# Attention outputs scaled in place by spread and turned inverse sums, with the split on GpSimd

## Chip, core and metric

One core of one Trainium2 chip. The metric is the device time of one launch, in microseconds; it is given as the median of three runs.

## What is computed

Eight graphs of 1024 nodes with 256 features. Each goes through an attention layer whose scores get a bias from the adjacency matrix, and then through a gated graph layer (aggregation by edge label, a dense layer, a gated update, a last normalisation). The change lies in the attention, of which the reference says:

```python
scores = jnp.einsum('bhqd,bhkd->bhqk', q, k) / np.sqrt(HD) + bias
attn = jax.nn.softmax(scores, axis=-1)
out = jnp.einsum('bhqk,bhkd->bhqd', attn, v)
out = out.transpose(0, 2, 1, 3).reshape(b, s, d)
x1 = residual + (out @ wo + bo)
```

with 8 heads of 32 features. The softmax's division by its row sum is done after the value product in both kernels. What changes is where and in which layout.

## The kernel before

A loop over the 8 graphs (`Fori`) holds two blocks for each: the attention layer with its feed-forward part, then the second layer together with the next graph's heads. The engines run program lists written out by hand and meet at semaphores; `Plan` (L22) gives each use of a PSUM room its number, and `full_of`, `free_of` and `unit_clear` wait for that number. PSUM has six rooms: R0 and R1 (two banks each, scores), T0 and T1 (turned probabilities), V (value product) and M (all else).

The attention is a software pipeline over 64 slots, s = 8 t + h, one for each tile t of 128 query rows and head h. In slot s TensorE does (the loop ahead of which `scores(0)` stands): `scores(s + 2)` into R0 or R1 (L1241, two matmuls); `attend` for a quarter of the value product of the unit before (L1263, 16 matmuls; a unit u is four heads, slots 4u to 4u+3, and its four quarters lie in slots 4u+4 to 4u+7); `turn_probs(s)` (L1250, eight transposes of the probabilities, four into T0 and four into T1). VectorE adds the bias to scores s + 2 and takes their row maximum (`score`, L1154), then copies T0 of slot s to SBUF (L1176), which ScalarE does in slots with s % 8 of 0 or 4. ScalarE takes the exponential of slot s (L1070), which also sums the rows and frees the room R, and then copies T1 of slot s - 1 (L1081). `scores(s + 2)` needs the room that the exponential of slot s frees. The first quarter of `attend` needs both copies of slot 4u+3.

A finished value product lies in V as features x queries. It goes on like this:

- slot 4u+7: ScalarE copies it to `ots` (L1086);
- slot 4u+8: TensorE turns it into M (`turn_out`, L1272); VectorE takes the reciprocal of the row sums (L1190) and multiplies, with the queries on the partitions and one inverse for each head (L1192, to `otok`);
- slot 4u+9: TensorE turns it back into M (`turn_back`, L1276);
- slot 4u+10: ScalarE writes the high part to `act_t` (L1090), VectorE the low part (`out_low`, L1159);
- slots 15, 23, ...: TensorE multiplies a tile's two units with wo (`project`, seven matmuls, lines L458 and L451 to L453, into M), and VectorE adds the residual one slot on (L1130).

Beside it: `edge_square` on VectorE (L370, slots with s % 8 = 4) and `edge_bias` on GpSimd (L376, L378) make the bias of a tile ahead; GpSimd's part starts when VectorE has scored the tile before. VectorE has two extra blocks, `moments` (L1111, L1114) in slot 40 and `normalise2(0)` (L1123) in slot 58. GpSimd turns variances into inverse deviations (L1030, L1031) and makes `hid_r` later (L1043, L1044).

The lines that a sentence can't say, the order of one slot on TensorE:

```python
if s + 2 < SLOTS:
    scores(s + 2)
if 4 <= s < SLOTS + 4:
    attend(s // 4 - 1, s % 4)
if s < SLOTS:
    turn_probs(s, 0)
    turn_probs(s, 1)
```

Of the kernel before, what the change touches and what calls it, by code (L numbers as in the profile page):

```python
# [13 lines left out]
P = 128  # L14
# [58 lines left out]
def gated_graph_layers(nc, x, adj, adj_t, ln1_g, ln1_b, ln2_g, ln2_b, wq, bq, wk, bk, wv, bv, wo, bo, w1, b1,  # L73
# [34 lines left out]
    def plan_first_layer(plan):  # L108
# [46 lines left out]
    with ctx:  # L155
# [42 lines left out]
        with ExitStack() as a:  # L198
            pt = a.enter_context(nc.sbuf_tensor("pt", [P, 2, 4, TT, P], F32))
            bias = a.enter_context(nc.sbuf_tensor("bias", [P, 2, S], F32))  # L200
            vtok = a.enter_context(nc.sbuf_tensor("vtok", [P, TT, D], F32))
            prob = a.enter_context(nc.sbuf_tensor("prob", [P, 2, S], F32))
            ots = a.enter_context(nc.sbuf_tensor("ots", [P, 2, P], F32))
            otok = a.enter_context(nc.sbuf_tensor("otok", [P, 2, 4, HD], F32))
# [14 lines left out]
        ctx.enter_context(nc.sbuf_tensor("phase_area", [P, 14880], F32))  # L219
# [22 lines left out]
        for i, (name, k) in enumerate((("bq", KD), ("bk", KD), ("g1", KD), ("b1n", KD), ("g2", KD), ("b2n", KD),  # L242
# [30 lines left out]
        ot_hi = sem("ot_hi")  # L273
# [10 lines left out]
                      ln_mv, ln_rstd, mv1_ready, rstd1_ready, z1_ready, z2_ready, kq_hi, edge_ready, split_done, dve_step, pool_step, bias_ready, scored, ot_hi, hid_parts,  # L284
# [704 lines left out]
        with nc.Fori(0, NBATCH) as b:  # L989
# [8 lines left out]
            with nc.Block() as block:  # L998
# [23 lines left out]
                def _(pool):  # L1022
# [31 lines left out]
                def _(act):  # L1054
# [10 lines left out]
                    for s in range(SLOTS + 8):  # L1065
# [38 lines left out]
                def _(dve):  # L1104
# [52 lines left out]
                    def out_low(u):  # L1157
                        dve.wait_ge(ot_hi, u + 1)
                        dve.tensor_tensor(act_t[:, LO, u % 2, (u // 2) * P:(u // 2 + 1) * P], plan.room(("ot", u))[:, 0:P],  # L1159
                                          act_t[:, HI, u % 2, (u // 2) * P:(u // 2 + 1) * P].bitcast(F32),  # L1160
                                          ALU.subtract).then_inc(plan.free_sem(("ot", u)), 1)
# [3 lines left out]
                    for s in range(SLOTS + 8):  # L1165
                        if s + 2 < SLOTS:
                            score(s + 2)
                        if s < SLOTS and s % HEADS not in BY_SCALAR:
# [11 lines left out]
                        if s % 8 == 4 and s // 8 + 2 < TT:  # L1180
# [6 lines left out]
                        if s % 4 == 0 and s >= 8:  # L1187
                            u = (s - 8) // 4
                            plan.free_of(dve, ("s", 4 * u + 3))
                            link(dve.reciprocal(rinv[:, 4 * u:4 * u + 4], rowsum[:, 4 * u:4 * u + 4]))  # L1190
                            plan.full_of(dve, ("otok", u))
# [203 lines left out]
```

## Time and profile before

| | us |
|---|---|
| median of 3 runs | 2680.13 |
| lowest, highest | 2679.23, 2685.22 |
| profiled execution, its own time | 2687.89 |
| span of its instructions | 2686.1 |
| PE busy | 2363.6 (88%) |
| PE weight loads | 1929.8 (72%) |
| DVE busy | 1773.7 (66%) |
| ACT busy | 1421.1 (53%) |
| POOL busy | 792.2 (29%) |

The profile is one execution on the chip. PE is TensorE, PEld its weight loads, DVE VectorE, ACT ScalarE, POOL GpSimd, SP the engine that only issues DMAs here. A timeline row gives start, length, engine, line of the kernel, operation, out<-in, shapes and count; a bracket gives the time that the engine was idle before it and whom it waited for. Lengths contain the latency of an instruction, so two rows of one engine may overlap: what an instruction takes from its engine is the distance between starts.

### The profile page before, as it was taken

What the parts mean: (1) busy time and instruction counts of PE and PEld (TensorE: products, weight loads), DVE (VectorE), ACT (ScalarE), POOL (GpSimd) and SP (SyncE); (2) the same over time, 40 slices, a digit from 0 to 9 for tenths busy, and PEclk for the clock granted to TensorE, in tenths of its full rate; (3) what the DMA queues carried; (4) which work ended last, traced back from release to release, by engine and by line L of the source; (5) the groups of instructions that cost most, each with busy time, mean ns of one, the idle gap of its engine ahead of it and who ended that gap; (6) DMA issues with size and microseconds to landing.
All of it is one profiled execution on the core that took longest, in us unless ns stands there. A gap on an engine that the chain in (4) does not pass through costs nothing. (4 is left out here: it accounts for less than half of the span.)

```text
span 2686.1 us, 57522 instructions
## 1 busy us (share of the span) xinstructions
PE 2363.6 (88%) x21760; PEld 1929.8 (72%) x21760; DVE 1773.7 (66%) x3946; ACT 1421.1 (53%) x2776; POOL 792.2 (29%) x720
## 2 busy tenths in 40 slices
PE   3899879998799987998979989799887998879988
PEld 3668866788667875768857688577876678757786
DVE  5787448864488645885558755587556874568744
ACT  3775237842387424883248723587236762367523
POOL 1320243212432134311342114331153211533015
PEclk9999999999899998999989999899998999989999
DMA  7312232122411224112241211412114131232213
GB/s 247 93 51 95 61 95 67 51 95 60 119 56 37 95 64 117 55 50 84 62 129 53 100 37 48 131 55 102 58 41 124 46 113 57 60 92 64 95 56 85
DMA packets 185513, 214.96 MB, mean 80 GB/s; under 512 B 14025, under 2 KB 151762, under 8 KB 182866
## 3 DMA queue, kind: packets, MB, share of 16 engines
q1 hardware_dynamic: 185170, 210.45, 25.4%
q8 instruction: 207, 3.39, 0.5%
q14 instruction: 136, 1.11, 0.1%
HBM read 150.62 MB, written 31.46 MB: 68 GB/s over the span
## 5 line engine op out<-in xcount | busy, mean ns | idle before, releaser
L1154 DVE CUSTOM_DVE_ANT_0 psum<-psum,bias 128x1024 f32<-128x1024 f32 x512 | 629.4, 1231 | 259.2 <-PE psum L1241 249.5
L1250 PE MATMUL psum<-ident,prob 128*128 128x128 f32 x4096 | 573.2, 284 | 16.4 <-DVE pt L1176 16.4
L1070 ACT ACTIVATE prob<-psum,negmax 128x1024 f32<-128x1024 f32 x512 | 572.2, 1118 | 18.4 <-DVE negmax L1154 18.4
L1250 PEld LDWEIGHTS psum<-ident,prob 128*128 128x128 f32 x4096 | 454.1, 144 | 123.4 <-issue 121.9
L1241 PE MATMUL psum<-late_or_stacks 96*128 96x512 f32 x1024 | 380.1, 455 | 110.1 <-PEq L992 59.8
L1081 ACT ACTIVATE pt<-psum 128x512 f32<-128x512 f32 x640 | 369.4, 597 | 184.8 <-PE psum L1250 184.8
L376 POOL TENSOR_SCALAR bias<-adj_i 128x1024 f32<-128x1024 int32 x65 | 243.9, 3752 | 730.2 <-DVE negmax L1154 545.6
L1263 PE MATMUL psum<-pt,vtok 128*32 128x128 f32 x8192 | 328.4, 279 | 2.7 <-DVE pt L1176 2.5
L433 ACT ACTIVATE tmp<-psum,cols 128x256 f32<-128x256 f32 (+1 forms) x388 | 199.5, 528 | 235.7 <-PE psum L453 118.4
L1263 PEld LDWEIGHTS psum<-pt,vtok 128*32 128x32 f32 x8192 | 193.6, 109 | 179.0 <-issue 173.8
L1176 DVE COPY pt<-psum 128x512 f32<-128x512 f32 x384 | 264.8, 689 | 13.8 <-PE psum L1250 13.8
L1241 PEld LDWEIGHTS psum<-late_or_stacks 96*128 96x128 f32 x1024 | 167.3, 203 | 136.6 <-ACT prob L1070 67.1
L777 PE MATMUL psum<-hid_r,n_mask 128*128 128x258 f32 x512 | 140.1, 304 | 52.1 <-DVE n_mask L495 38.8
L451 PE MATMUL psum<-n_mask,weights 128*128 128x256 f32 x512 | 161.2, 315 | 26.8 <-ACT tmp L433 21.8
L378 POOL TENSOR_TENSOR bias<-bias,edge 128x1024 f32<-128x1024 f32 x65 | 155.2, 2387 | 9.2 <-DVE peaks L370 3.9
L452 PE MATMUL psum<-n_mask,weights 128*128 128x256 f32 x512 | 146.0, 285 | 0.0
L453 PE MATMUL psum<-n_mask,weights 128*128 128x256 f32 x512 | 145.9, 285 | 0.0
L777 PEld LDWEIGHTS psum<-hid_r,n_mask 128*128 128x128 f32 x512 | 106.4, 208 | 53.5 <-issue 53.5
L451 PE MATMUL psum<-weights,wide 128*128 128x256 f32 x512 | 144.6, 282 | 0.0
L453 PE MATMUL psum<-weights,wide 128*128 128x256 f32 x512 | 144.5, 282 | 0.0
L452 PE MATMUL psum<-weights,wide 128*128 128x256 f32 x512 | 144.5, 282 | 0.0
L778 PE MATMUL psum<-hid_r,n_mask 128*128 128x258 f32 x512 | 137.1, 301 | 0.0
(138 smaller groups left out, 4723.6 us busy)
## 6 DMA issues: line engine op xcount, KB each, us to landing
late_or_stacks<-late_weights SPq DMA_DIRECT2D x16, 2560.0 KB, 12.2
adj_i<-in_adj SPq DMA_DIRECT2D x65, 512.0 KB, 4.0
adj_i<-in_adj_t SPq DMA_DIRECT2D x64, 512.0 KB, 4.2
late_or_stacks<-qk_parts SPq DMA_DIRECT2D x216, 128.0 KB, 2.4
late_or_stacks<-q_parts SPq DMA_DIRECT2D x195, 128.0 KB, 2.6
q_parts<-qk_parts SPq DMA_DIRECT2D x34, 512.0 KB, 3.9
xin<-in_x SPq DMA_DIRECT2D x9, 1024.0 KB, 5.2
out_y<-x SPq DMA_DIRECT2D x64, 128.0 KB, 1.7
```

The source lines that it names most:

```text
L376: link(pool.tensor_scalar(bias[:, slot, :], adj_i[:, slot, :], 0.0, NEG, ALU.is_le, ALU.mult))
L451: pe.matmul(dst, lhs[HI], rhs[HI], start=first, stop=False)
L452: pe.matmul(dst, lhs[HI], rhs[LO], start=False, stop=False)
L453: return pe.matmul(dst, lhs[LO], rhs[HI], start=False, stop=last)
L777: pe.matmul(dst, mask[:, n % 4, k, :], hid_r[:, k, HI, :], start=(k == 0), stop=False)
L1070: act.activation(prob[:, s % 2, :], plan.room(("s", s)), ACT.Exp, bias=negmax[:, s:s + 1], scale=-1.0, accum_out=rowsum[:, s:s + 1]).then_ ...
L1081: act.activation(pt[:, u % 2, h, 4 * i:4 * i + 4, :].rearrange("p k q -> p (k q)"), plan.room(("t", s - 1, i)), ACT.Copy).then_inc(plan.fr ...
L1154: dve.tensor_tensor_reduce(plan.room(("s", s)), plan.room(("s", s)), bias[:, t % 2, :], -1.0, BIG, ALU.add, ALU.min, negmax[:, s:s + 1]).t ...
L1176: dve.tensor_copy(pt[:, u % 2, h, 0:4, :].rearrange("p k q -> p (k q)"), plan.room(("t", s, 0))).then_inc(plan.free_sem(("t", s, 0)), 1)
L1241: ins = pe.matmul(plan.room(("s", s))[:, i * 512:(i + 1) * 512], qstack[:, t % 2, h, :], kstack[:, h, i * 512:(i + 1) * 512], start=True, ...
L1250: ins = pe.transpose(plan.room(("t", s, i))[:, k * P:(k + 1) * P], prob[:, s % 2, (4 * i + k) * P:(4 * i + k + 1) * P], ident[:, :])
L1263: ins = pe.matmul(plan.room(("pv", u))[h * HD:(h + 1) * HD, 0:P], vtok[:, k, (4 * g + h) * HD:(4 * g + h + 1) * HD], pt[:, u % 2, h, k, :] ...
```

## The change

The inverse sums are brought to the layout of the value product, where before the product was brought to the layout of the sums. For unit u:

- VectorE takes the reciprocal in slot 4u+4 (it stood in slot 4u+8), as soon as the unit's last exponential is done;
- GpSimd spreads it: `spread_inverse` copies the four columns, each 32 times, to `by_row` (128x128);
- TensorE turns `by_row` into M in slot 4u+5 (`turn_inverse`), the only transpose that a unit has left;
- ScalarE copies it to `inverse` in slot 4u+6;
- VectorE multiplies the value product straight out of V into `ots` in slot 4u+7 (`out_scaled`), between its score and its copy of T0;
- GpSimd writes the high and the low part (`split_out`).

ScalarE's copies to `ots` and `act_t`, VectorE's subtraction and one of two transposes are gone. `edge_square` moves from s % 8 = 4 to s % 8 = 5. GpSimd's list becomes: `split_out(2t-2)`, `spread_inverse(2t-1)`, `edge_bias` of tile t + 1, `split_out(2t-1)`, `spread_inverse(2t)`. `edge_bias` now stands behind a reciprocal of slot 8t.

```diff
         for u in range(UNITS):
             plan.add(("pv", u), "V")
-            plan.add(("otok", u), "M")
-            plan.add(("ot", u), "M")
-            if u % 2:
-                plan.add(("wo", u // 2), "M")
+            plan.add(("by_row", u), "M")
+            if u % 2 == 0 and u:
+                plan.add(("wo", u // 2 - 1), "M")
+        plan.add(("wo", TT - 1), "M")
...
-                    for t in range(1, TT):
-                        if t >= 2:
-                            pool.wait_ge(scored, HEADS * (t - 1))
-                        edge_bias(pool, link, t - 1, t % 2, (t + 1) // 2)
-                    for blk in range(NBLK):
-                        inverse_deviation(4 * blk, 4)
+                    def spread_inverse(u):
+
+                        pool.wait_ge(rows_inverse, u + 1)
+                        if u >= 2:
+                            plan.full_of(pool, ("by_row", u - 2))
+                        pool.tensor_copy(by_row[:, u % 2, :, :],
+                                         rinv[:, 4 * u:4 * u + 4].rearrange("p (h a) -> p h a", a=1).broadcast_to([P, 4, HD])).then_inc(rows_spread, 1)
+
+                    def split_out(u):
+
+                        at = slice((u // 2) * P, (u // 2 + 1) * P)
+                        plan.free_of(pool, ("pv", u))
+                        link(pool.tensor_copy(act_t[:, HI, u % 2, at], ots[:, u % 2, :]))
+                        pool.tensor_tensor(act_t[:, LO, u % 2, at], ots[:, u % 2, :], act_t[:, HI, u % 2, at].bitcast(F32),
+                                           ALU.subtract).then_inc(out_parts, 1)
+
+                    for t in range(TT + 1):
+                        if t >= 1:
+                            split_out(2 * t - 2)
+                            spread_inverse(2 * t - 1)
+                        if t + 1 < TT:
+                            if t >= 1:
+                                pool.wait_ge(scored, HEADS * t)
+                            edge_bias(pool, link, t, (t + 1) % 2, (t + 2) // 2)
+                        if t == TT - 2:
+                            inverse_deviation(0, 4)
+                        if t >= 1:
+                            split_out(2 * t - 1)
+                        if t < TT:
+                            spread_inverse(2 * t)
+                    inverse_deviation(4, 4)
...
-                        if s % 4 == 3 and 7 <= s < SLOTS + 4:
-                            u = (s - 7) // 4
-                            plan.full_of(act, ("pv", u))
-                            act.activation(ots[:, u % 2, :], plan.room(("pv", u))[:, 0:P], ACT.Copy).then_inc(plan.free_sem(("pv", u)), 1)
-                        if s % 4 == 2 and s >= 10:
-                            u = (s - 10) // 4
-                            plan.full_of(act, ("ot", u))
-                            act.activation(act_t[:, HI, u % 2, (u // 2) * P:(u // 2 + 1) * P], plan.room(("ot", u))[:, 0:P],
-                                           ACT.Copy).then_inc(ot_hi, 1)
+                        if s % 4 == 2 and 6 <= s < SLOTS + 4:
+                            u = (s - 6) // 4
+                            plan.full_of(act, ("by_row", u))
+                            if u >= 2:
+                                plan.free_of(act, ("pv", u - 2))
+                            act.activation(inverse[:, u % 2, :], plan.room(("by_row", u))[:, 0:P], ACT.Copy).then_inc(plan.free_sem(("by_row", u)), 1)
...
-                    def out_low(u):
...
+                    def out_scaled(u):
+
+                        plan.full_of(dve, ("pv", u))
+                        plan.free_of(dve, ("by_row", u))
+                        if u >= 2:
+                            dve.wait_ge(out_parts, u - 1)
+                        dve.tensor_tensor(ots[:, u % 2, :], plan.room(("pv", u))[:, 0:P], inverse[:, u % 2, :],
+                                          ALU.mult).then_inc(plan.free_sem(("pv", u)), 1)
...
                         if s + 2 < SLOTS:
                             score(s + 2)
+                        if s % 4 == 3 and 7 <= s < SLOTS + 4:
+                            out_scaled((s - 7) // 4)
...
-                        if s % 8 == 4 and s // 8 + 2 < TT:
+                        if s % 8 == 5 and s // 8 + 2 < TT:
...
-                        if s % 4 == 0 and s >= 8:
-                            u = (s - 8) // 4
+                        if s % 4 == 0 and 4 <= s <= SLOTS:
+                            u = s // 4 - 1
                             plan.free_of(dve, ("s", 4 * u + 3))
...
+                            dve.reciprocal(rinv[:, 4 * u:4 * u + 4], rowsum[:, 4 * u:4 * u + 4]).then_inc(rows_inverse, 1)
-                        if s % 4 == 2 and s >= 10:
-                            out_low((s - 10) // 4)
...
-                    def turn_out(u):
-                        plan.unit_clear(pe, ("otok", u))
-                        plan.free_of(pe, ("pv", u))
-                        pe.transpose(plan.room(("otok", u))[:, 0:P], ots[:, u % 2, :], ident[:, :]).then_inc(plan.full_sem(("otok", u)), 1)
...
+                    def turn_inverse(u):
+                        plan.unit_clear(pe, ("by_row", u))
+                        pe.wait_ge(rows_spread, u + 1)
+                        pe.transpose(plan.room(("by_row", u))[:, 0:P], by_row[:, u % 2, :, :].rearrange("p h d -> p (h d)"),
+                                     ident[:, :]).then_inc(plan.full_sem(("by_row", u)), 1)
...
-                        plan.free_of(pe, ("ot", 2 * t + 1))
+                        pe.wait_ge(out_parts, 2 * t + 2)
...
-                        if s % 4 == 0 and s >= 8:
-                            turn_out((s - 8) // 4)
-                        if s % 4 == 1 and s >= 9:
-                            turn_back((s - 9) // 4)
+                        if s % 4 == 1 and 5 <= s < SLOTS + 4:
+                            turn_inverse((s - 5) // 4)
```

Lines of the changed kernel are named otherwise: L1070 is L1098 there, L1081 is L1109, L1154 is L1179, L1176 is L1206, L370 is L373.

ScalarE, slots 5 to 8 of a tile pair, before:

```order
L1070 ACTIVATE prob,rowsum<-psum,negmax 128x1024 [waits full_T1,scored]
L1081 ACTIVATE pt<-psum 128x512 [waits full_V,full_T1]
L1090 ACTIVATE act_t<-psum 128x128 [waits full_M]
L1070 ACTIVATE prob,rowsum<-psum,negmax 128x1024 [waits full_T1,scored]
L1081 ACTIVATE pt<-psum 128x512 [waits full_V,full_T1]
L1086 ACTIVATE ots<-psum 128x128 [waits full_V]
L1070 ACTIVATE prob,rowsum<-psum,negmax 128x1024 [waits full_T1,scored]
```

and after:

```order
L1098 ACTIVATE prob,rowsum<-psum,negmax 128x1024 [waits full_T1,scored]
L1109 ACTIVATE pt<-psum 128x512 [waits full_V,full_T1]
L1116 ACTIVATE inverse<-psum 128x128 [waits free_V,full_M]
L1098 ACTIVATE prob,rowsum<-psum,negmax 128x1024 [waits full_T1,scored]
L1109 ACTIVATE pt<-psum 128x512 [waits full_V,full_T1]
L1098 ACTIVATE prob,rowsum<-psum,negmax 128x1024 [waits full_T1,scored]
```

The copy behind the value product (`full_V`) no longer stands between two exponentials; the one that reads M has another source and stands where it stood.

VectorE, from the copy in slot 3 to the copy in slot 6 of a tile, before:

```order
L1176 COPY pt<-psum 128x512 [waits full_V,full_T0]
L1154 ISA psum,negmax<-psum,bias 128x1024 [waits bias_ready,full_R0]
L1154 ISA negmax 128x1
L370 ISA edge,peaks<-adj_i 128x1024 [waits bias_ready,adj_in0]
L370 ISA peaks 128x1
L1190 RECIPROCAL rinv<-rowsum 128x4 [waits free_R1]
L1192 TENSOR_TENSOR otok<-psum,rinv 128x128 [waits full_M,dve_step]
L1154 ISA psum,negmax<-psum,bias 128x1024 [waits bias_ready,full_R1]
L1154 ISA negmax 128x1
L1176 COPY pt<-psum 128x512 [waits full_V,full_T0]
L1154 ISA psum,negmax<-psum,bias 128x1024 [waits bias_ready,full_R0]
```

and after, from the multiplication ahead of that copy on:

```order
L1188 TENSOR_TENSOR ots<-psum,inverse 128x128 [waits out_parts,free_M,full_V]
L1206 COPY pt<-psum 128x512 [waits full_V,full_T0]
L1179 ISA psum,negmax<-psum,bias 128x1024 [waits bias_ready,full_R0]
L1179 ISA negmax 128x1
L1220 RECIPROCAL rinv<-rowsum 128x4 [waits free_R1]
L1179 ISA psum,negmax<-psum,bias 128x1024 [waits bias_ready,full_R1]
L1179 ISA negmax 128x1
L1206 COPY pt<-psum 128x512 [waits full_V,full_T0]
L373 ISA edge,peaks<-adj_i 128x1024 [waits bias_ready,adj_in0]
L373 ISA peaks 128x1
L1179 ISA psum,negmax<-psum,bias 128x1024 [waits bias_ready,full_R0]
```

The multiplication stands ahead of the copy in slot 3, and `edge_square` behind the copy in slot 5.

GpSimd of the changed kernel, one tile (before, this piece held L376 and L378 alone):

```order
L1048 CAST act_t<-ots 128x128 [waits free_V]
L1049 TENSOR_TENSOR act_t<-ots,act_t 128x128 [waits pool_step]
L1041 COPY by_row<-rinv 128x128 [waits full_M,rows_inverse]
L379 TENSOR_SCALAR bias<-adj_i 128x1024 [waits adj_in1,scored]
L381 TENSOR_TENSOR bias<-bias,edge 128x1024 [waits edge_ready,pool_step]
L1048 CAST act_t<-ots 128x128 [waits free_V]
L1049 TENSOR_TENSOR act_t<-ots,act_t 128x128 [waits pool_step]
L1041 COPY by_row<-rinv 128x128 [waits full_M,rows_inverse]
```

Each of GpSimd's copies to `by_row` is now waited for by TensorE.

## Rows read from the trace of the kernel before

**Rows 1.** Busy us by window: length, PE, PEld, DVE, ACT, POOL, PEclk, DMA share, GB/s.

```profile
399.70:548.20 148.50, 139.97 (x1596) 101.69 (x1596) 124.75 (x243) 117.80 (x229) 44.45 (x16) 0.97 0.20 59
```

**Rows 2.** Timeline of PE, one tile's slots: each L1241 begins a slot.

```profile
507.85 0.73 PE L1241 MATMUL psum<-late_or_stacks 96*128 96x512 f32 x2 [0.47 <-ACT prob L1070]
508.51 0.64 PE L1263 MATMUL psum<-pt,vtok 128*32 128x128 f32 x16
509.08 1.09 PE L1250 MATMUL psum<-ident,prob 128*128 128x128 f32 x8
...
510.04 0.71 PE L1241 MATMUL psum<-late_or_stacks 96*128 96x512 f32 x2
...
512.21 0.71 PE L1241 MATMUL psum<-late_or_stacks 96*128 96x512 f32 x2
...
514.30 0.73 PE L1241 MATMUL psum<-late_or_stacks 96*128 96x512 f32 x2
...
517.29 0.63 PE L1241 MATMUL psum<-late_or_stacks 96*128 96x512 f32 x2
...
519.67 0.71 PE L1241 MATMUL psum<-late_or_stacks 96*128 96x512 f32 x2
...
521.85 0.71 PE L1241 MATMUL psum<-late_or_stacks 96*128 96x512 f32 x2
...
523.93 0.50 PE L1241 MATMUL psum<-late_or_stacks 96*128 96x512 f32 x1
```

**Rows 3.** Timeline of ACT, the same tile.

```profile
507.68 0.60 ACT L1081 ACTIVATE pt<-psum 128x512 f32<-128x512 f32 x1
508.16 1.12 ACT L1070 ACTIVATE prob<-psum,negmax 128x1024 f32<-128x1024 f32 x1
...
512.38 0.60 ACT L1081 ACTIVATE pt<-psum 128x512 f32<-128x512 f32 x1 [0.43 <-PE psum L1250]
...
513.04 1.12 ACT L1070 ACTIVATE prob<-psum,negmax 128x1024 f32<-128x1024 f32 x1
...
514.56 0.60 ACT L1081 ACTIVATE pt<-psum 128x512 f32<-128x512 f32 x1 [0.31 <-PE psum L1250]
515.67 0.28 ACT L1086 ACTIVATE ots<-psum 128x128 f32<-128x128 f32 x1 [0.52 <-PE psum L1263]
515.84 1.11 ACT L1070 ACTIVATE prob<-psum,negmax 128x1024 f32<-128x1024 f32 x1
```

**Rows 4.** Timeline of DVE, the same tile, slots 4 and 5.

```profile
508.61 1.23 DVE L1154 CUSTOM_DVE_ANT_0 psum<-psum,bias 128x1024 f32<-128x1024 f32 x1 [0.83 <-PE psum L1241]
...
509.76 1.22 DVE L370 CUSTOM_DVE_ANT_0 edge<-adj_i 128x1024 f32<-128x1024 int32 x1
...
511.12 0.29 DVE L1192 TENSOR_TENSOR otok<-psum,rinv 128x128 f32<-128x128 f32 x1
511.32 1.22 DVE L1154 CUSTOM_DVE_ANT_0 psum<-psum,bias 128x1024 f32<-128x1024 f32 x1
...
512.46 0.69 DVE L1176 COPY pt<-psum 128x512 f32<-128x512 f32 x1
```

**Rows 5.** Timeline of DVE and PE at slot 60, behind `normalise2(0)`.

```profile
545.88 0.69 DVE L1176 COPY pt<-psum 128x512 f32<-128x512 f32 x1
...
546.67 0.64 PE L1263 MATMUL psum<-pt,vtok 128*32 128x128 f32 x16 [0.32 <-DVE pt L1176]
```

**Rows 6.** Whole span, by source line: length in ns, min/median/max.

```profile
L376 POOL TENSOR_SCALAR bias<-adj_i x65: 3629/3634/4672, 37.2 to 2648.0; 128x1024 f32<-128x1024 int32 x65
L1044 POOL TENSOR_TENSOR hid_r<-x,hid_r x64: 723/738/821, 248.1 to 2579.3; 128x256 fp32r<-128x256 f32 x64
L370 DVE CUSTOM_DVE_ANT_0 edge<-adj_i x65: 1215/1223/1787, 43.4 to 2641.8; 128x1024 f32<-128x1024 int32 x65
L1154 DVE CUSTOM_DVE_ANT_0 psum<-psum,bias x512: 1216/1233/1268, 73.8 to 2511.5; 128x1024 f32<-128x1024 f32 x171
```

**Rows 7.** Groups by line and shape: mean ns of one behind the busy time.

```profile
L378 POOL TENSOR_TENSOR bias<-bias,edge 128x1024 f32<-128x1024 f32 x65 | 155.2, 2387 | 9.2 <-DVE peaks L370 3.9
```

More of the change, by code:

```diff
@@ L202, in gated_graph_layers @@
             prob = a.enter_context(nc.sbuf_tensor("prob", [P, 2, S], F32))
+            inverse = a.enter_context(nc.sbuf_tensor("inverse", [P, 2, P], F32))
+            by_row = a.enter_context(nc.sbuf_tensor("by_row", [P, 2, 4, HD], F32))
             ots = a.enter_context(nc.sbuf_tensor("ots", [P, 2, P], F32))
-            otok = a.enter_context(nc.sbuf_tensor("otok", [P, 2, 4, HD], F32))
         with ExitStack() as a:
@@ L218, in gated_graph_layers @@
             gates = a.enter_context(nc.sbuf_tensor("gates", [P, 2, 2 * D], F32))
-        ctx.enter_context(nc.sbuf_tensor("phase_area", [P, 14880], F32))
+        ctx.enter_context(nc.sbuf_tensor("phase_area", [P, 15104], F32))
         psum = ctx.enter_context(nc.psum_tensor("psum", [P, 8 * 512], F32))
@@ L272, in gated_graph_layers @@
         scored = sem("scored")
-        ot_hi = sem("ot_hi")
+        rows_inverse = sem("rows_inverse")
+        rows_spread = sem("rows_spread")
+        out_parts = sem("out_parts")
         hid_parts = sem("hid_parts")
@@ L283, in gated_graph_layers @@
         batch_sems = [*full.values(), *free.values(), x_in, *adj_in, late_in,
-                      ln_mv, ln_rstd, mv1_ready, rstd1_ready, z1_ready, z2_ready, kq_hi, edge_ready, split_done, dve_step, pool_step, bias_ready, scored, ot_hi, hid_parts,
+                      ln_mv, ln_rstd, mv1_ready, rstd1_ready, z1_ready, z2_ready, kq_hi, edge_ready, split_done, dve_step, pool_step, bias_ready, scored, rows_inverse, rows_spread, out_parts, hid_parts,
                       ht_hi, mask_ready, w_ready, agg_hi, tanh_done, gru_out, z3_ready, y_ready]
@@ L1155, in score @@
                                                  ALU.min, negmax[:, s:s + 1]).then_inc(scored, 1)
-                    def out_low(u):
[L1158 to L1161, printed above, removed]
+                    def out_scaled(u):
[5 more added lines that the diff above has]
+                                          ALU.mult).then_inc(plan.free_sem(("pv", u)), 1)
                     score(0)
@@ L1186, in _ @@
                                 moments(x1, range(4))
-                        if s % 4 == 0 and s >= 8:
-                            u = (s - 8) // 4
+                        if s % 4 == 0 and 4 <= s <= SLOTS:
+                            u = s // 4 - 1
                             plan.free_of(dve, ("s", 4 * u + 3))
-                            link(dve.reciprocal(rinv[:, 4 * u:4 * u + 4], rowsum[:, 4 * u:4 * u + 4]))
-                            plan.full_of(dve, ("otok", u))
-                            dve.tensor_tensor(otok[:, u % 2, :, :], plan.room(("otok", u))[:, 0:P].rearrange("p (h d) -> p h d", d=HD),
-                                              rinv[:, 4 * u:4 * u + 4].rearrange("p (h a) -> p h a", a=1).broadcast_to([P, 4, HD]),
-                                              ALU.mult).then_inc(plan.free_sem(("otok", u)), 1)
-                        if s % 4 == 2 and s >= 10:
-                            out_low((s - 10) // 4)
+                            dve.reciprocal(rinv[:, 4 * u:4 * u + 4], rowsum[:, 4 * u:4 * u + 4]).then_inc(rows_inverse, 1)
                         if s == SLOTS - 6:
@@ L1267, in attend @@
                             ins.then_inc(plan.full_sem(("pv", u)), 1)
-                    def turn_out(u):
-                        plan.unit_clear(pe, ("otok", u))
-                        plan.free_of(pe, ("pv", u))
-                        pe.transpose(plan.room(("otok", u))[:, 0:P], ots[:, u % 2, :], ident[:, :]).then_inc(plan.full_sem(("otok", u)), 1)
-                    def turn_back(u):
-                        plan.free_of(pe, ("otok", u))
-                        pe.transpose(plan.room(("ot", u))[:, 0:P], otok[:, u % 2, :, :].rearrange("p h d -> p (h d)"),
-                                     ident[:, :]).then_inc(plan.full_sem(("ot", u)), 1)
+                    def turn_inverse(u):
[3 more added lines that the diff above has]
+                                     ident[:, :]).then_inc(plan.full_sem(("by_row", u)), 1)
                     def project(t):
```

## The prediction

> **What bounds the kernel now.** I read the busy times by engine first. In a graph's 64 attention slots TensorE is busy 140.0 of 148.5 us, VectorE 124.8, ScalarE 117.8, GpSimd 44.5 [rows 1]. So TensorE sets the pace, but about 8 us of these are not its work, and the question is what stands in them. The timeline of TensorE over one tile shows it: the starts of the score matmuls are the slot borders. The starts 507.85, 510.04, 512.21, 514.30, 517.29, 519.67, 521.85 and 523.93 give slots 4, 5, 6, 7, 0, 1, 2 the lengths 2.19, 2.17, 2.09, 2.99, 2.38, 2.18 and 2.08 us [rows 2]. A slot with nothing beside its 26 matmuls takes 2.09. A transpose of the output adds 0.09 to 0.10 (slots 4, 5, 1), wo adds 0.9 (slot 7). Slot 0 has 0.19 more than slot 4 has: there `turn_out` waits for the residual to leave M. And at the border from slot 3 to slot 4 stands a bracket, a wait for ScalarE's exponential [rows 2].
>
> The timeline of ScalarE tells what is late there. In a slot of the kind s % 4 = 3 its copy of T1 is followed by the copy to `ots`, which waits 0.52 us for the value product, and only 0.17 after its start does the next exponential begin [rows 3]. That one starts 1.54 us into the slot (515.84 against 514.30), and the score matmuls follow an exponential's start by 1.26 us (513.04 to 514.30) [rows 2, 3]. So such a slot needs 2.80 us, 0.71 more than its matmuls. In slot 7 wo's 0.9 us hide this; in slot 3 nothing does.
>
> **The change, part by part**, for one graph, against the profiled execution (2687.89 us; the median of the runs is 7.8 lower).
>
> (a) The copy to `ots` goes, with its wait. The exponential then follows the copy of T1, which starts 0.26 us into the slot (514.56) and takes 0.48 of the engine (507.68 to 508.16): start at 0.74, done for TensorE at 2.00, under 2.09 [rows 2, 3]. It happens in slots 7 (which has no wo yet), 11, 19, 27, 35, 43, 51, and in 59, which is a case of its own in (e). Seven times 0.71: **-5.0 us**.
>
> (b) What is late next: the first quarter of `attend`, in the slot behind, needs the copy of T1 of slot 4u+3. TensorE now comes 0.7 us earlier, the copy does not: start at 2.09 + 0.26 of slot 3, 0.60 long, thus 0.86 into slot 4, and TensorE follows a copy's end by 0.10 (546.57 to 546.67), thus 0.96; it would come at 0.66 (508.51 against 507.85) [rows 2, 3, 5]. Wait: 0.30. VectorE's copy of T0 is not the later one: score at 0.76, 1.15 long, then `out_scaled` with the 0.20 that L1192 takes, then 0.69: end at 2.80, against 2.95 [rows 2, 4]. Where wo stands in between (slots 16, 24, ...), the wait is hidden. Slots 8, 12, 20, ..., 52, seven times 0.30: **+2.1**.
>
> (c) `turn_out` goes, sixteen times 0.10: -1.6; and its wait for M in slots 16, 24, ..., 56, six times 0.19: -1.1. The new transpose stands where `turn_back` stood and costs what that cost; it needs M from the residual a slot later than `turn_out` did, and finds it free. Together **-2.7**.
>
> (d) `edge_square` moves behind a copy. From the start of slot 5: score 0.76 to 1.91, copy to 2.52, `edge_square` 1.15 to 3.67 (L370 and L1154 both take 1.15 from start to next start) [rows 4]. Slot 6 begins at 2.17, so its score, due at 2.93, is 0.74 late; the copy of slot 6 runs 4.82 to 5.51, TensorE sees it at 5.61 and would turn slot 7 at 2.17 + 2.09 + 1.23 = 5.49 (1.23 is 509.08 - 507.85) [rows 2, 4]. Six times 0.12, I take 0.15: **+0.9**. Before, the slot of `edge_square` had no copy and nobody waited.
>
> (e) In slots 58 to 60 VectorE carries four normalisations; `attend` already waits 0.32 for its copy [rows 5]. The 0.7 of slot 59 only uncovers that backlog. Likewise behind `moments` in slot 40 VectorE is late, and now GpSimd and `turn_inverse` wait behind the late reciprocal too. I take nothing for both, with bounds of -0.7 and +0.7 together: **0**.
>
> (f) ScalarE loses a copy in slots 3 and 7 and keeps one in slots 2 and 6: copy and small copy take 0.66 (512.38 to 513.04), the exponential's result comes exactly at the slot's end (514.30) [rows 2, 3]. No margin there, as before. VectorE loses 0.2 us a unit, hidden.
>
> (g) GpSimd gains three instructions a unit, 128x128. Rows bound one: 0.74 us (twice the columns, two inputs) from above, nothing from below [rows 6]. I take 0.4, half the columns. From the start of slot 0 of a tile: reciprocal at about 2.4, spread to 2.8, bias 3.63 + 2.39 to 8.9 [rows 6, 7], split to 9.8, but the next reciprocal comes at 10.5, in slot 4; spread to 11.0. `turn_inverse` stands at the end of slot 5, at 12.9. Cover: 1.9 us after the reciprocal, 2.7 us for GpSimd's own work. What is queued behind a late `turn_inverse` is all of TensorE, first the scores. The bias is due in slot 6 (12.9 + 0.8) and is ready by 8.9. Behind GpSimd's wait for the reciprocal only its own list stands. **0**.
>
> VectorE and GpSimd can also hold each other up. When `edge_square` and the bias work meet (at the head of a graph) L376 took 4.67 instead of 3.63 us, or L370 1.79 instead of 1.22; the score, at L1154, never took over 1.27 though GpSimd is often at work beside it [rows 6]. In my schedule GpSimd is done at 11.0 and `edge_square` begins at 8.5 + 2.4 + 2.5 = 13.4, so they don't meet. The Trainium skill (SBUF — State Buffer, "SBUF: two separate sides") says that VectorE instructions with two SBUF inputs and GpSimd's lock a shared port for a whole instruction; by that rule they could cost each other a whole instruction where they meet. The trace agrees that `edge_square` is such an instruction and the score is not.
>
> Tail and head: all DMAs stay, their conditions (`bias_ready`, the scores) come one to four slots later and are not due before the second layer.
>
> Sum: -5.0 + 2.1 - 2.7 + 0.9 = -4.7 us a graph, of 148.5; eight graphs: -38 us. 2687.89 - 38 = 2650 for such an execution, 1.4%; against the median, 2680.13 - 38 = **2642 us**.
>
> **The rivals.**
>
> No wait moves in (A): `attend` finds its copies (ScalarE runs further ahead than I think) and `edge_square` stays hidden. Then (b) and (d) are nought: 3.0 us more a graph, 24 in all, 2618 us. For it: both are differences of 0.1 to 0.3 us between long sums. Against: the copy's start is fixed by TensorE's own transposes. Chance 0.12.
>
> VectorE falls behind in slot 5 (B): `edge_square` meets GpSimd's split or spread there, 0.57 us as L370 shows [rows 6], or the copies behind it wait. Six times eight times 0.57 is 27 us: 2669. Against: 2.4 us lie between them. Chance 0.10.
>
> The same time (D): the exponential waits for something else that I took as early, the score say, and the slots stay at 2.8: 2680. Chance 0.04.
>
> Slower (C): GpSimd's chain sets the end. TensorE, which waited for it nowhere in the slots, now waits in `turn_inverse` twice a tile. Four small instructions stand on that chain in a tile (spread, split of two, spread). With 2.7 us of cover it decides from 0.4 + 0.7 = 1.1 us each, half more than the row of twice the size. At 1.5 us each TensorE would lose 4 x 1.1 - 2.7 = 1.7 us a tile, 56 tiles, 95 us: 2737. The gain is cancelled at 1.25 us each. For it: a small instruction can have a fixed cost that no row of this size shows. Chance 0.05.
>
> **How the numbers follow.** Forecast 0.69 (its own range 2628 to 2658: (e) with 6 us to either side, (b) and (d) by 0.1 us a time), A 0.12, B 0.10, D 0.04, C 0.05. The range 2618 to 2668 takes in the forecast, A's middle and half of B. A measurement of this kernel tells 0.2% (5.4 us) from no change: faster 0.90, same 0.05 (D and edges), slower 0.05 (C).
>
> **What would show it.** In the changed trace: slot 3 at 2.1 us with no bracket for L1098; the first L1287 of slot 4 with a wait of 0.3 for ScalarE's copy at L1109 and slot 4 at 2.4; slot 0 at 2.1; slot 7 at 3.1 with L1274 waiting for L1206; a tile at 18.2 us instead of 18.9. Wrong if L1296 waits for GpSimd's L1041 for more than some tens of ns, if GpSimd's small instructions are over 1 us, if L1098 still holds up L1265 in slot 3, or if L373 grows over 1.3 us.

## The result and the profile after

The changed kernel takes **2647.32 us** (median of 4 runs, 2637.56 to 2651.94) against 2680.56 for the kernel before, a ratio of 0.9868 with an interval of 0.9838 to 0.9898. Two more measurements of it beside the experiments gave 2643.73 and 2647.36 us (ratios 0.9870, 0.9852 to 0.9887, and 0.9889, 0.9871 to 0.9907). It was forecast at 2642, 38 us down; it is 33 us down.

The page of the profiled execution, its parts on the span and the busy time, which answer to the table of before:

```profile
span 2646.2 us, 57618 instructions
...
PE 2325.0 (88%) x21632; PEld 1913.7 (72%) x21632; DVE 1736.4 (66%) x3818; ACT 1397.3 (53%) x2648; POOL 921.8 (35%) x1104
```

The second graph's slots, by engine, as [rows 1] (the columns are the same):

```profile
393.00:538.30 145.30, 137.09 (x1581) 101.80 (x1582) 121.15 (x232) 115.51 (x216) 58.72 (x59) 0.96 0.21 61
```

3.2 us less for this graph's slots 0 to 60, and GpSimd works 14 us more in them. The 3.2 are two parts. Slots 5 to 60 take 132.65 us before and 127.80 after, to 0.03 us in each of the eight graphs: 4.85 less. Slots 0 to 4 take 1.7 us more in this graph, but they differ from graph to graph in one and the same kernel, 14.9 to 17.9 us before and 15.1 to 17.7 after, so the change can't be read from them. TensorE's timeline over a tile, as [rows 2]; each L1265 begins a slot, from slot 0 on.

```profile
471.94 0.63 PE L1265 MATMUL psum<-late_or_stacks 96*128 96x512 f32 x2
...
473.93 0.71 PE L1265 MATMUL psum<-late_or_stacks 96*128 96x512 f32 x2
...
476.10 0.71 PE L1265 MATMUL psum<-late_or_stacks 96*128 96x512 f32 x2
...
478.19 0.73 PE L1265 MATMUL psum<-late_or_stacks 96*128 96x512 f32 x2
...
480.27 0.71 PE L1265 MATMUL psum<-late_or_stacks 96*128 96x512 f32 x2
...
480.56 0.60 ACT L1109 ACTIVATE pt<-psum 128x512 f32<-128x512 f32 x1 [0.42 <-PE psum L1274]
...
481.30 0.64 PE L1287 MATMUL psum<-pt,vtok 128*32 128x128 f32 x16 [0.31 <-ACT pt L1109]
...
482.72 0.71 PE L1265 MATMUL psum<-late_or_stacks 96*128 96x512 f32 x2
...
484.90 0.71 PE L1265 MATMUL psum<-late_or_stacks 96*128 96x512 f32 x2
...
486.98 0.72 PE L1265 MATMUL psum<-late_or_stacks 96*128 96x512 f32 x2
...
490.09 0.63 PE L1265 MATMUL psum<-late_or_stacks 96*128 96x512 f32 x2
```

The starts give these slot lengths. In tiles 2 to 6 of every graph they hold to 0.02 us, except in slots 41 to 43 and 55:

| slot | before | forecast | after |
|---|---|---|---|
| 0 | 2.38 | 2.09 | 1.99 |
| 1 | 2.18 | 2.18 | 2.17 |
| 2 | 2.08 | 2.08 | 2.09 |
| 3 | 2.80 | 2.09 | 2.08 |
| 4 | 2.19 | 2.39 | 2.45 |
| 5 | 2.17 | 2.17 | 2.18 |
| 6 | 2.09 | 2.09 | 2.08 |
| 7 | 2.99 | 3.14 | 3.11 |
| tile | 18.88 | 18.23 | 18.15 |

Slot 3 has no bracket any more. Slot 4 has the new one, for ScalarE's copy of T1. The added instructions, by source line (length in ns, min/median/max), with those who wait for them:

```profile
L1041 POOL COPY by_row<-rinv x128: 285/289/292, 88.0 to 2478.5; 128x128 f32<-128x128 f32 x128
...
L1296 PE MATMUL psum<-ident,by_row x128: 272/273/328, 90.1 to 2479.8; 128*128 128x128 f32 x128
...
  POOL by_row L1041: 2.9, 8
```

TensorE waits for GpSimd's spread 8 times in 128, once a graph, 2.9 us in all. The graphs' attention begins every 322.2 us instead of 327.0 (first starts of the scores, seven distances); of these 4.8 us, 4.4 lie in slots 8 to 60 (125.7 to 121.3 us). In two more profiles of the changed kernel the distance is 321.3 and 321.8 us, with slots 8 to 60 unchanged: the distance carries the uneven slots 0 to 4.

### The profile page after: what moved, and what is told of

Its sections match the earlier page's. It is cut to its first block and busy times, and to the rows that moved or that the text cites. A ratio compares the mean times of both kernels' runs of the same rounds, so it can differ in the third digit from the quotient of the medians.

```text
span 2646.2 us, 57618 instructions
## 1 busy us (share of the span) xinstructions
PE 2325.0 (88%) x21632; PEld 1913.7 (72%) x21632; DVE 1736.4 (66%) x3818; ACT 1397.3 (53%) x2648; POOL 921.8 (35%) x1104
## 5 line engine op out<-in xcount | busy, mean ns | idle before, releaser
L1179 DVE CUSTOM_DVE_ANT_0 psum<-psum,bias 128x1024 f32<-128x1024 f32 x512 | 629.2, 1230 | 279.9 <-PE psum L1265 278.3
L1098 ACT ACTIVATE prob<-psum,negmax 128x1024 f32<-128x1024 f32 x512 | 570.2, 1114 | 17.1 <-DVE negmax L1179 15.6
L1109 ACT ACTIVATE pt<-psum 128x512 f32<-128x512 f32 x640 | 369.2, 596 | 221.4 <-PE psum L1274 221.2
L1265 PE MATMUL psum<-late_or_stacks 96*128 96x512 f32 x1024 | 378.4, 454 | 81.0 <-PEq L995 60.7
L1206 DVE COPY pt<-psum 128x512 f32<-128x512 f32 x384 | 263.7, 687 | 10.2 <-PE psum L1274 10.2
L1265 PEld LDWEIGHTS psum<-late_or_stacks 96*128 96x128 f32 x1024 | 164.3, 200 | 92.4 <-issue 67.6
L1048 POOL CAST act_t<-ots 128x128 fp32r<-128x128 f32 x128 | 37.5, 293 | 501.2 <-DVE ots L1188 501.2
L780 PE MATMUL psum<-hid_r,n_mask 128*128 128x258 f32 x512 | 140.2, 305 | 51.0 <-issue 31.6
L567 POOL TENSOR_TENSOR gates<-x,tn 128x256 f32<-128x256 f32 x64 | 54.2, 848 | 271.7 <-ACT tn L623 271.7
```

The source lines that it names most:

```text
L1098: act.activation(prob[:, s % 2, :], plan.room(("s", s)), ACT.Exp, bias=negmax[:, s:s + 1], scale=-1.0, accum_out=rowsum[:, s:s + 1]).then_ ...
L1109: act.activation(pt[:, u % 2, h, 4 * i:4 * i + 4, :].rearrange("p k q -> p (k q)"), plan.room(("t", s - 1, i)), ACT.Copy).then_inc(plan.fr ...
L1179: dve.tensor_tensor_reduce(plan.room(("s", s)), plan.room(("s", s)), bias[:, t % 2, :], -1.0, BIG, ALU.add, ALU.min, negmax[:, s:s + 1]).t ...
L1206: dve.tensor_copy(pt[:, u % 2, h, 0:4, :].rearrange("p k q -> p (k q)"), plan.room(("t", s, 0))).then_inc(plan.free_sem(("t", s, 0)), 1)
L1265: ins = pe.matmul(plan.room(("s", s))[:, i * 512:(i + 1) * 512], qstack[:, t % 2, h, :], kstack[:, h, i * 512:(i + 1) * 512], start=True, ...
```

## Experiments

Twelve runs, all with the edit shown against the kernel that is named. "Slot" lengths are distances of score matmuls in the trace, as above.

**One part alone, on the kernel before.** VectorE makes the copy to `ots`, in the place of `out_scaled`; the transposes stay.

```diff
-                            act.activation(ots[:, u % 2, :], plan.room(("pv", u))[:, 0:P], ACT.Copy).then_inc(plan.free_sem(("pv", u)), 1)
...
+                        if s % 4 == 3 and 7 <= s < SLOTS + 4:
+                            u = (s - 7) // 4
+                            plan.full_of(dve, ("pv", u))
+                            dve.tensor_copy(ots[:, u % 2, :], plan.room(("pv", u))[:, 0:P]).then_inc(plan.free_sem(("pv", u)), 1)
```

> The kernel before, with one part of the change alone: the copy of the value product to ots is made by VectorE, where out_scaled will stand, and not by ScalarE. Both transposes and all else stay. My theory: slot 3 goes from 2.80 to 2.09 us (seven times that counts), the slot behind it from 2.20 to 2.5 (attend waits for ScalarE's copy of T1), so 2.7 us less a graph: 2659 us. Rival (the transposes and the layout are what pays): about 2680 us.

2666.16 us, ratio to before 0.9954 (0.9939 to 0.9970): 13 us less, where 20 was expected. Slots 3 and 4 are as expected, 2.08 and 2.56:

```profile
460.97 0.72 PE L1241 MATMUL psum<-late_or_stacks 96*128 96x512 f32 x2
...
463.04 0.71 PE L1241 MATMUL psum<-late_or_stacks 96*128 96x512 f32 x2
...
463.32 0.60 ACT L1081 ACTIVATE pt<-psum 128x512 f32<-128x512 f32 x1 [0.40 <-PE psum L1250]
...
464.07 0.64 PE L1263 MATMUL psum<-pt,vtok 128*32 128x128 f32 x16 [0.31 <-ACT pt L1081]
...
465.57 0.27 PE L1272 MATMUL psum<-ident,ots 128*128 128x128 f32 x1
```

Taking ScalarE out from behind the value product removes 0.7 us in slot 3 and lets half of it return in slot 4. What slot 59 gives (2.80 to 2.09) is lost in slot 60 (2.58 to 3.50), which wasn't expected. This part is worth about 13 of the 33 us; in slots 8 to 60 it gives 1.6 of the 4.4 us a graph. No run takes the transposes out alone. From this trace to that of the changed kernel slot 0 falls from 2.38 to 1.99, slot 4 from 2.56 to 2.45 and slot 60 from 3.50 to 3.17 us, and all three are slots that a transpose has left.

**The wait alone, on the changed kernel.** ScalarE waits for the value product in slots 4u+7 and copies nothing.

```diff
+                        if s % 4 == 3 and 7 <= s < SLOTS + 4:
+                            plan.full_of(act, ("pv", (s - 7) // 4))
```

> The changed kernel with ScalarE waiting for the value product in slots 4u+7 as it did before, and copying nothing there. My theory: the exponential of slot 3 starts at 1.37 us instead of 0.74, slot 3 takes 2.63 us, and the slot behind loses its 0.36 us wait: 0.2 us more, seven times a graph: 2657 us. Rival (the copy, not the wait, was the cost): 2647 us.

2657.74 us (0.9926, 0.9911 to 0.9941), 10 to 14 more than the changed kernel, as expected.

```profile
460.53 0.72 PE L1267 MATMUL psum<-late_or_stacks 96*128 96x512 f32 x2
...
461.90 1.11 ACT L1098 ACTIVATE prob<-psum,negmax 128x1024 f32<-128x1024 f32 x1 [0.51 <-PE psum L1289]
...
463.16 0.73 PE L1267 MATMUL psum<-late_or_stacks 96*128 96x512 f32 x2 [0.30 <-ACT prob L1098]
...
463.82 0.65 PE L1289 MATMUL psum<-pt,vtok 128*32 128x128 f32 x16
```

The exponential starts 1.37 us into the slot, slot 3 takes 2.63 us, and the wait of the slot behind is gone (0.66 us from its start to L1289, slot 4 at 2.09). So wait and return are one mechanism. Most of the cost was the wait: of the 0.72 us of slot 3 it brings back 0.55, and the 0.17 that are left (2.63 to 2.80) are the time from the copy's start to the exponential's in [rows 3].

**Where TensorE does the first quarter of `attend`.** In slots with s % 4 = 0 it stands behind the turned probabilities.

```diff
-                        if 4 <= s < SLOTS + 4:
+                        if 4 <= s < SLOTS + 4 and s % 4:
                             attend(s // 4 - 1, s % 4)
                         if s < SLOTS:
                             turn_probs(s, 0)
                             turn_probs(s, 1)
+                        if 4 <= s < SLOTS + 4 and s % 4 == 0:
+                            attend(s // 4 - 1, s % 4)
```

> In slots with s % 4 = 0 the value product's first quarter stands behind the turned probabilities instead of ahead of them. My theory (the 0.37 us that slot 4 is too long is the wait for ScalarE's copy of T1): that wait goes, but the transposes, which come earlier, now wait about 0.2 us for VectorE's copy of T0, which out_scaled pushes back. Slot 4 goes from 2.45 to about 2.28 us, seven times a graph: about 10 us less, 2637 us. Rival (slot 4 is long for another reason, the V room or the scores): slot 4 stays at 2.45, 2647 us.

2654.23 us (0.9906, 0.9887 to 0.9925), no gain and rather a loss; slot 4 at 2.43. The wait is gone, and the time is there all the same:

```profile
465.53 0.72 PE L1265 MATMUL psum<-late_or_stacks 96*128 96x512 f32 x2
466.39 1.06 PE L1274 MATMUL psum<-ident,prob 128*128 128x128 f32 x8
467.39 0.64 PE L1287 MATMUL psum<-pt,vtok 128*32 128x128 f32 x16
467.96 0.73 PE L1265 MATMUL psum<-late_or_stacks 96*128 96x512 f32 x2
```

The transposes start at 0.86 instead of 0.66, the wait for T0 that was expected. But they then occupy TensorE for 1.00 us before `attend` begins, where in the usual order the scores follow after 0.84 to 0.87. So the forecast's 2.28 was short by that. Slots 8 to 60 take 122.05 us, 0.7 more than in the changed kernel; slots 8 and 60 have 0.2 each of it, and slots 0, 1 and 5 are 0.02 to 0.03 longer.

The same, and `out_scaled` behind VectorE's copy of T0:

```diff
-                        if s % 4 == 3 and 7 <= s < SLOTS + 4:
-                            out_scaled((s - 7) // 4)
...
+                        if s % 4 == 3 and 7 <= s < SLOTS + 4:
+                            out_scaled((s - 7) // 4)
                         if s == 0:
                             edge_square(dve, 0, 1, 1)
```

> As the run before, and out_scaled stands behind VectorE's copy of T0 instead of ahead of it. My theory: both waits go, slot 4 is at 2.1 us, 0.36 less, seven times a graph: about 20 us less than the changed kernel, 2627 us. Rival (the place early in VectorE's order is what pays, since the V room or GpSimd's split is due): slots 4 or 8 get longer, and the time is 2647 us or more.

2641.82 us (0.9866, 0.9850 to 0.9882) beside 2643.73 for the changed kernel: no difference that the times can tell, where 20 us were expected. Slot 4 falls to 2.25, not to 2.1, and slots 0, 1 and 5 grow by 0.02 to 0.03 each. Slots 8 to 60 take 120.54 us, 0.8 less.

```profile
462.20 0.71 PE L1265 MATMUL psum<-late_or_stacks 96*128 96x512 f32 x2
462.88 1.07 PE L1274 MATMUL psum<-ident,prob 128*128 128x128 f32 x8
463.88 0.65 PE L1287 MATMUL psum<-pt,vtok 128*32 128x128 f32 x16
464.45 0.73 PE L1265 MATMUL psum<-late_or_stacks 96*128 96x512 f32 x2
```

The wait for T0 is gone (0.68), the 1.00 us remain. They are the same whether the transposes start at 0.86 or at 0.68, so they aren't a wait for a copy. The early place in VectorE's order pays nothing by itself: the rival, that V or the split is due, would have made slots 4 or 8 longer than in the run before.

**Where TensorE waits for T1.** `attend`'s first two quarters read only what was copied from T0; the wait for T1 moves to the third.

```diff
                             plan.free_of(pe, ("t", 4 * u + 3, 0))
-                            plan.free_of(pe, ("t", 4 * u + 3, 1))
+                        if quarter == 2:
+                            plan.free_of(pe, ("t", 4 * u + 3, 1))
```

> The changed kernel, but attend waits for ScalarE's copy of T1 of slot 4u+3 ahead of its third quarter, which is the first that reads it, two slots later. My theory: the wait of 0.37 us goes; what is late next is VectorE's copy of T0, which ends 0.72 us into slot 4, so the quarter starts at 0.86 instead of 1.03. Slot 4 goes from 2.45 to 2.29 us, 1.1 us a graph: 9 us less than the changed kernel, about 2636. Rival (order and shape switches on TensorE make slot 4 long, as they did where attend stood last): 2.45 stays.

2638.45 us (0.9856, 0.9837 to 0.9875) beside 2647.36: 9 us less, as expected. Slots 8 to 60 take 120.51 us instead of 121.36, which is 7 us in eight graphs. Slot 4 at 2.29:

```profile
459.54 0.72 PE L1265 MATMUL psum<-late_or_stacks 96*128 96x512 f32 x2
459.57 0.68 DVE L1206 COPY pt<-psum 128x512 f32<-128x512 f32 x1
...
460.40 0.64 PE L1288 MATMUL psum<-pt,vtok 128*32 128x128 f32 x16
```

The copy of T0 ends at 460.25 and `attend` starts 0.15 later. This is the term (b) of the prediction, taken apart. `attend` starts at 0.86 instead of 1.03 us into the slot, so 0.17 us belong to T1; the 0.20 down to 0.66 are held by VectorE's copy of T0, which `attend` follows by 0.15.

**`edge_square` back in its old slot.** `if s % 8 == 5` becomes `if s % 8 == 4` again.

> edge_square back to s % 8 = 4, ahead of the reciprocal; all else as in the changed kernel. My theory (slot 7 is 0.11 us too long since the copies behind edge_square are late): slot 7 and 0 together lose 0.1 us, six times a graph, about 6 us less: 2641 us; the reciprocal is 1.15 us later and still covered (2.2 us). Rival (the reciprocal is what matters, TensorE then waits for by_row): slot 5 grows, 2655 us or more.

2639.71 us (0.9863, 0.9846 to 0.9880) beside 2643.73, too near to tell by the times. The trace tells: slot 7 at 2.99 (467.55 to 470.53 in one tile) instead of 3.11, all other slots unchanged, and slots 8 to 60 together 120.7 us instead of 121.35. In slot 7 of a graph, which has no wo, it is 2.09 instead of 2.20. The move of `edge_square` in the change costs 0.11 us six times a graph.

**How much cover GpSimd's spread has.** It is made four times, and nine times.

```diff
+                        for _ in range(3):
+                            link(pool.tensor_copy(by_row[:, u % 2, :, :],
+                                                  rinv[:, 4 * u:4 * u + 4].rearrange("p (h a) -> p h a", a=1).broadcast_to([P, 4, HD])))
                         pool.tensor_copy(by_row[:, u % 2, :, :],
```

> The changed kernel with GpSimd's spread copy made four times, one behind another (about 1.15 us more). The trace of the changed kernel has 1.3 us between the spread's end and turn_inverse for odd units, 2.2 for even ones, and 0.15 for unit 9, behind moments. My theory (GpSimd is off the path up to that cover): only unit 9 waits, 1.0 us a graph, 8 us: 2655 us. Rival (GpSimd's chain already holds TensorE up somewhere): 16 units x 1.15 us x 8, about 2790 us.

2664.59 us (0.9947, 0.9933 to 0.9960), 17 to 21 more than the changed kernel. TensorE waits 16 times, not 8:

```profile
  POOL by_row L1044: 15.7, 16
```

Slot 41 (unit 9, behind `moments`) is 1.06 us longer, as expected, and slot 53 by 0.8, which wasn't: there the list of GpSimd has the inverse deviation ahead of unit 12, and unit 11's longer spread as well. All other 14 units of a graph are unmoved by 1.1 us.

> The same with nine copies (about 3.0 us more), past the cover of both. My theory: odd units wait 1.7 us, even ones 0.9, unit 9 2.9: some 22 us a graph, 175 us: about 2820 us, with L1296 waiting for L1041. Rival (TensorE's wait is made up for in the slots behind, where it waits for others anyway): under 2740 us.

2958.59 us (1.1053, 1.1028 to 1.1078): slower by 280 us, where 140 to the kernel before was expected. The odd units' slots come as worked out (slot 1 at 3.88, 1.7 more). The even ones of tiles 0 to 5 are 1.9 to 2.3 us longer and not 0.9. In each of the six tiles with an `edge_square` one of the nine copies takes far longer than its 0.30 us (rows of POOL, DVE and PE in one slot 5):

```profile
520.22 1.34 POOL L1044 COPY by_row<-rinv 128x128 f32<-128x128 f32 x1
```

```profile
520.19 1.22 DVE L373 CUSTOM_DVE_ANT_0 edge<-adj_i 128x1024 f32<-128x1024 int32 x1
```

```profile
521.71 0.30 PE L1299 MATMUL psum<-ident,by_row 128*128 128x128 f32 x1 [1.72 <-POOL by_row L1044]
```

The copy was issued 0.03 us after `edge_square` began and ended 1.04 us late. So GpSimd's lateness doesn't grow evenly: past its cover it runs into VectorE's instruction that reads adjacency twice.

TensorE's waits for the spread sum to 227 us (128 of them). That is 52 more than the 175 expected, and six late copies a graph of 1.04 us make 50. The rest of the time is in slots where TensorE doesn't wait at all: some of the slots 2, 3, 6 and 7 grew by up to 1.4 us. The expectation had no term for that. Slot 22 of the second graph takes 3.50 us instead of 2.08, TensorE busy throughout, with a granted clock of 0.54 (497.12 to 500.62), near the lower of its two levels, 1.2 of 2.4 GHz. In the slot before it TensorE had been busy 2.43 of 4.51 us. This doesn't follow each time: behind slot 29, busy 2.44 of 4.16 us, slot 30 has a clock of 1.00 and takes 2.06. Over the graph's slots 0 to 60 TensorE is busy 147.4 us at a mean clock of 0.92, where the changed kernel has 137.1 at 0.96. These 10 us, eight times, and the 227 come to 309 of the 311 us that this run lies above the changed kernel.

**The split on VectorE.**

```diff
-                            split_out(2 * t - 2)
...
-                        if t >= 1:
-                            split_out(2 * t - 1)
...
+                        if s % 4 == 0 and s >= 8:
+                            u = s // 4 - 2
+                            at = slice((u // 2) * P, (u // 2 + 1) * P)
+                            plan.free_of(dve, ("pv", u))
+                            link(dve.tensor_copy(act_t[:, HI, u % 2, at], ots[:, u % 2, :]))
+                            dve.tensor_tensor(act_t[:, LO, u % 2, at], ots[:, u % 2, :], act_t[:, HI, u % 2, at].bitcast(F32),
+                                              ALU.subtract).then_inc(out_parts, 1)
```

> The changed kernel with the split of ots on VectorE, behind the reciprocal in slots 4u+8, instead of on GpSimd. My theory (VectorE has room in slots without a copy, and GpSimd's part of the change pays nothing by itself): same as the changed kernel within 3 us, slots 0 and 1 at most 0.1 us longer. Rival (VectorE's time is what the split on GpSimd saves): 0.5 us a unit, 60 us more, about 2705.

2649.50 us (0.9893, 0.9871 to 0.9915) beside 2647.36: no difference that can be told. All slots are as in the changed kernel but one, slot 42 behind `moments`, 0.5 us longer. That GpSimd makes the split pays next to nothing here.

**A faster version.** The wait for T1 in the third quarter, `edge_square` in its old slot, and VectorE's two blocks spread out:

```diff
-                        if s % 8 == 5 and s // 8 + 2 < TT:
+                        if s % 8 == 4 and s // 8 + 2 < TT:
...
+                            if s <= 40:
+                                t = s // 8 - 2
+                                ins = dve.bn_stats(stats[:, t, :], x1[:, t, :])
                             if s == 40:
-                                moments(x1, range(4))
+                                link(ins)
+                                for t in range(4):
+                                    ins = dve.bn_aggr(mv[:, t, :], stats[:, t, :])
+                                ins.then_inc(ln_mv, 1)
...
-                            normalise2(0)
+                            wait_for_deviation()
+                        for i in {SLOTS - 6: (0,), SLOTS - 4: (1, 2), SLOTS - 2: (3,)}.get(s, ()):
+                            normalise(z[:, i, :], x1, i, z2_ready)
```

> The run before, with edge_square in s % 8 = 4, the statistics of moments taken one tile at a time behind each residual, and normalise2(0) spread over slots 58, 60 and 62. My theory (VectorE's blocks are what makes slots 7, 41 and 60 long): slot 7 2.99 instead of 3.10 (six times), slot 41 2.17 instead of 2.73, slot 60 2.3 instead of 3.18. With the 1.1 us of the run before 3.2 us a graph, 25 us in all: about 2619 us. Rival (the time comes back in the tail of the attention): slots shorten, and the time between two graphs' starts does not.

**2616.18 us** (0.9775, 0.9758 to 0.9791), 31 us below the changed kernel beside it and 64 below the kernel before. Slots 7, 41 and 60 have 2.99, 2.17 and 2.29 us. In slot 60, the changed kernel and then this one:

```profile
535.16 0.71 PE L1265 MATMUL psum<-late_or_stacks 96*128 96x512 f32 x2
536.91 0.65 PE L1287 MATMUL psum<-pt,vtok 128*32 128x128 f32 x16 [1.04 <-DVE pt L1206]
```

```profile
527.56 0.71 PE L1273 MATMUL psum<-late_or_stacks 96*128 96x512 f32 x2
528.43 0.64 PE L1296 MATMUL psum<-pt,vtok 128*32 128x128 f32 x16 [0.15 <-DVE pt L1206]
```

The distance of two graphs falls from 321.8 to 317.8 us, 3.2 of it in slots 8 to 60. The time doesn't come back behind the attention.

**The changed kernel again**, beside each of two sets:

> The changed kernel again, beside the next three on one chip. Every theory: about 2647 us, slot 4 at 2.45 us with a wait of about 0.3 us of L1287 for L1109, slot 7 at 3.1 us, a tile at 18.1 us.

> The changed kernel once more, beside these three on one chip: 2640 to 2650 us.

Both came out so, 2643.73 and 2647.36 us; slots 8 to 60 take 121.34, 121.35 and 121.36 us in the three profiles of this kernel. Its slots are thus known far better than its time.

## Why the prediction was right

**(a)** held to 0.01 us: slot 3 fell from 2.80 to 2.08, and by the two runs with the wait and the copy the cause is ScalarE's wait for the value product. In slot 7 of a graph 0.58 came instead of 0.71 (2.78 to 2.20), and 0.11 of the difference is the `edge_square` of (d).

**(b)** was the right mechanism, 0.36 instead of 0.30 us. TensorE follows ScalarE's copy after 0.14 us (481.16 to 481.30), and the 0.10 taken for that was from a copy of VectorE [rows 5]. The copy itself starts 0.29 us into the slot (480.56 against 480.27) and not 0.26. Slots 8, 12, 20 and on lose that seven times a graph, 2.5 us and not 2.1.

**(c)** was too small. A slot that follows wo takes 1.99 us and not 2.09; the rows of before show it, where `attend` starts 0.57 us behind the scores and not 0.66, but I read the length of slot 0 against slot 4.

```profile
517.29 0.63 PE L1241 MATMUL psum<-late_or_stacks 96*128 96x512 f32 x2
517.86 0.65 PE L1263 MATMUL psum<-pt,vtok 128*32 128x128 f32 x16
```

So the residual held `turn_out` up by 0.29 us and not by 0.19, six times a graph: 3.3 us and not 2.7.

**(d)** 0.11 us where 0.12 was worked out and 0.15 taken; putting `edge_square` back returns just that.

**(e)** taken as nothing, and nearly that. Slots 40 to 42 went from 7.19 to 6.85 us, 0.34 less where (c) alone gives 0.39. Slots 58 to 60 went from 7.47 to 7.36, the 0.1 of their `turn_out`: what slot 59 gave came back in slot 60. VectorE's backlog, which ScalarE's wait had hidden, stands open now (1.04 us in slot 60), and `turn_inverse` waits 0.36 us for GpSimd in slot 41.

```profile
494.74 0.30 PE L1296 MATMUL psum<-ident,by_row 128*128 128x128 f32 x1 [0.36 <-POOL by_row L1041]
```

**(g)** GpSimd's small instructions take 0.29 us (spread), 0.29 and 0.46 (split), against 0.4 taken for each. From the spread's end to `turn_inverse` 2.2 us pass for most even units and 1.3 for the odd ones, which I had not worked out. For unit 9 it is 0.14, which is TensorE's delay behind the spread: there it has no cover and waits 0.36 already. Unit 12 has 1.6, and 1.1 on each of two spreads, with GpSimd's other work between them, was too much. The rival (C) stood nearer than the text said, though still not near. It said that the gain is cancelled when each of the four instructions takes 1.25 us, 3.4 us more in a tile than the 0.4 taken. Four copies in place of one, 1.1 us more twice a tile, already cancelled half.

By these sizes the sum for a graph is -4.9 (a) + 2.5 (b) - 3.3 (c) + 0.6 (d, without slot 7, which (a) has already) = -5.1 us. Some 0.3 of (c) lies outside slots 5 to 60; for these slots it comes to -4.8, against 4.85 measured. The errors of (b) and (c) went in opposite directions, so the sum owes its closeness partly to luck.

Eight times 4.85 is 39 us, the 38 that was forecast, while the medians of the three measurements lie 32 to 34 us below before's. The two profiled executions are 39.9 us apart, but before's took 7 us more than the median of its kernel. The intervals of the first two measurements reach to 38 us, that of the third only to 35. Where the 5 us between 39 and 34 or less lie stays open: slots 0 to 4 and the work behind the attention differ by up to 3 us between graphs of one kernel, which is more than 5 us in eight graphs. Of the rivals, (A) was excluded by the bracket in slot 4, (D) by slot 3, (B) by `edge_square`'s median of 1.215 us (L373) and slot 5's 2.18, and (C) by the eight short waits.

## What to carry to other kernels

Write the slot lengths of a steady loop next to each other and price every excess over the plain slot; that gave each slot's change to 0.1 us, which busy shares (88% before and after) could not. When a wait of 0.7 us goes, look for the wait that it hid: here half of it came back one slot later, and half of that was mended not in the engine waited for but by asking for a buffer only ahead of the part that reads it. Making the engine that sets the pace wait can cost more than the wait: with nine copies TensorE's own work also took 10 us more a graph, at a lower granted clock. A block of work on an engine with slack costs nothing only while every slot's share fits; spreading two such blocks over slots, with two smaller edits, gave as much again as the whole change.

## What the runs showed of the hardware

The order of matmuls of different shapes has a price. Scores, `attend`, transposes take 2.08 to 2.09 us; scores, transposes, `attend` took 2.25 with no wait left in between: from the transposes' start to the start of the 32-column products 1.00 us pass, to the start of the scores 0.84 to 0.87. And after wo the same score matmuls let `attend` begin at 0.57 instead of 0.66 us.

A GpSimd copy of 0.30 us that was issued just behind VectorE's `edge_square`, whose two inputs are both in SBUF, took 1.34. The Trainium skill (SBUF — State Buffer, "SBUF: two separate sides") says that of a VectorE instruction with two SBUF inputs and a GpSimd one that reads SBUF, whichever comes first holds the shared port for all of it; the 1.04 us of delay agree with most of `edge_square`'s 1.22. It bears on the cover that work on GpSimd needs: the one late copy paid for its lateness twice.

TensorE's granted clock is not full throughout. In the 10 us ahead of the second graph's first scores (383.00 to 392.99 in the changed kernel) TensorE is busy 1.1 us, and then the clock is 0.50 in slot 0 and 0.58 in slot 1, the lower level; the kernel before has 0.50 and 0.57 there. In slots 4 to 11 it is 1.00. With nine copies it fell inside the attention too, to 0.54 in slot 22, behind a slot with 2.1 us without work.
